# A four-block transformer kernel with its calls in a new order on every engine

## The chip, the cores and the metric

The kernel runs on one core of a Trainium2 chip. The core has five engines with a queue of instructions each, which they work through in order: TensorE (matrix products and transposes, PE in the profile, its weight loads PEld), VectorE (DVE), ScalarE (ACT), GpSimd (POOL) and SyncE (SP, which starts DMAs). They tell each other through semaphores when something is ready. The metric is the time of one execution on the device in microseconds.

## What is computed

Four sublayers follow each other, each with a residual and a layer norm behind it. x has 2 x 1024 rows of 128.

```python
x = _layernorm(x + _L0_attn_ref(x, ...))   # 16 heads of 8, rope, rms norm; pattern = (scores / 8)**2 * causal
x = _layernorm(x + _L0_ffn_ref(x, ...))    # silu(gate) * up, then down; inputs and weights quantized in blocks of 16
x = _layernorm(x + _L1_attn_ref(x, ...))   # gelu(x @ keys.T), divided by its norm, @ values
x = _layernorm(x + _L1_ffn_ref(x, ...))    # gelu(x @ w1 + b1) @ w2 + b2
```

The attention of the first sublayer has no softmax, so all earlier rows can be summed up in a state: a block of 128 rows takes its own pattern and what the state holds.

## The kernel before

The 1024 rows of each of the two batches are cut into 8 pieces of 128; a piece of both batches together is a pair, u = 0 to 7. All steps are small functions that take u, each of which belongs to one engine, waits on the semaphores of what it needs, issues one to some 30 instructions and raises a semaphore of its own name. Behind the functions of an engine stands the list of calls, some 200 for TensorE and ScalarE, 400 for VectorE and 110 for GpSimd, written out one after the other. Pairs overlap in these lists: while pair 5 is in the first sublayer, pair 2 is in the third.

The steps of one pair, in the order in which they need each other, with the engine: project (TensorE, q, k and v), bias_qk and bias_v (VectorE, read project's banks), square_qk (ScalarE), head_sums, head_inverse and scale_v (VectorE), turn_cos, turn_sin, turn_sum (VectorE, rope), transpose_qk (TensorE), copy_k and widen_q (ScalarE), scores0 and scores1 (TensorE, one for each batch), square0a to square1b (ScalarE, L819, the squares, which empty the banks of scores), causal0a to causal1b (GpSimd, L2046, an affine select that zeroes what lies above the diagonal: 32 in all), z_pattern (TensorE). multiply_feats and multiply_last (VectorE) make the features that add_state (TensorE) sums up in bank 0; take_state (VectorE, L1436) and turn_state (TensorE, L487) bring the state on, z_state (TensorE) uses it. Then z_scaled (VectorE), output_projection (TensorE, L496), ln1_in, ln1_sums, ln1_moments (VectorE), ln1_veps, ln1_root (GpSimd) and ln1_out (VectorE, L1320); the other norms have the same steps as ln2, ln3 and ln4, their sums on L1307. The second sublayer quantizes in nine calls of VectorE, amax, near, scale, inverse, divide, grid, add, subtract and out, as qx for its input and qh for its hidden values; qx_out feeds transpose_xq, gate and up (TensorE, L521), and qh_out (L1245) feeds transpose_h (TensorE, L531) and mlp_down. The third has transpose_x2, key_scores, gelu_scores and square_g (ScalarE), sum_squares, mean_squares and weigh_values (TensorE), g_root (GpSimd) and ln3_in (VectorE, L1550); the fourth has transpose_x3 (TensorE, L332), copy_x3 (ScalarE), ffn_up (L603), gelu_ffn (ScalarE), ffn_down, add_b2 (GpSimd) and ln4_in. qgu and qdown quantize the weights once.

PSUM has eight banks; bank 0 holds the state, and the seven others are shared by all TensorE steps. BANK gives the first bank of each call, BANKS the steps that take two or four, and PSUM_TURNS the order in which calls take them. From these bank_free builds the waits: a TensorE call waits until the readers of whatever held its banks before are done (FREED_BY). scores0 and scores1 take four banks each. The order of the work is thus what the lists say; nothing is decided at run time.

## Time and profile before

| what | value |
|---|---|
| time, median of 3 runs | 227.67 us (226.05 to 227.77) |
| span of the profiled execution | 223.8 us |
| TensorE busy | 199.3 us (89%) |
| VectorE busy | 191.9 us (86%) |
| ScalarE busy | 133.4 us (60%) |
| GpSimd busy | 83.2 us (37%) |

The profile is of one execution and counts from the first instruction to the last; the time of a run has some microseconds around that. TensorE's busy time includes what an instruction spends in its pipeline, so that neighbours overlap; what a call costs is read from its start to the start of the next. Idle time is printed in brackets with what ended it.

### The profile page before, as it was taken

How to read it: one execution, taken by the hardware profiler on the slowest of the kernel's cores; microseconds unless marked ns; L12 is line 12 of the kernel's file. 1: busy time of each engine (PE TensorE's matmuls, PEld its weight loads, DVE VectorE, ACT ScalarE, POOL GpSimd, SP SyncE). 2: the span in 40 equal slices, each digit the busy share in tenths (PEclk: the TensorE clock that was granted, in tenths of full speed). 3: DMA queues.
4: the chain of work that ended last, by engine and by line, in shares of the span. 5: the costliest groups of instructions: out<-in, count | busy, mean ns of one | idle time of the engine just before them, and what ended most of it. 6: DMA issues, size and time to landing. Idle time of an engine off the chain costs nothing.

```text
span 223.8 us, 5460 instructions
## 1 busy us (share of the span) xinstructions
PE 199.3 (89%) x1879; PEld 150.1 (67%) x1879; DVE 191.9 (86%) x516; ACT 133.4 (60%) x257; POOL 83.2 (37%) x124
## 2 busy tenths in 40 slices
PE   7456888979996999999899999899999999999990
PEld 7124256636764677597677978667879779897780
DVE  0699989989999999999999999998979999643444
ACT  0369589985572778787737782669135534563620
POOL 5005309039025043601870264054552043354251
PEclk9995899999999999999999999999999999999998
DMA  6930001010010000000000000000000000000001
GB/s 203 351 101 0 4 0 51 0 47 3 3 48 3 0 21 6 0 4 1 4 0 3 0 3 1 3 0 28 0 3 1 23 3 0 23 3 23 25 25 50
DMA packets 6075, 5.99 MB, mean 27 GB/s; under 512 B 1440, under 2 KB 5408, under 8 KB 6048
## 3 DMA queue, kind: packets, MB, share of 16 engines
q1 hardware_dynamic: 5184, 4.99, 7.0%
q10 hardware_dynamic: 864, 0.65, 0.9%
q8 instruction: 16, 0.26, 0.5%
q14 instruction: 11, 0.09, 0.1%
HBM read 4.58 MB, written 1.05 MB: 25 GB/s over the span
## 4 chain that ended last, share of the span: by engine, by line
PE 46%; DVE 21%; issue 17%; ACT 6%; POOL 5%; DMA 2%; ACTq 1%; POOLq 0%; DVEq 0%
PE psum L326 11%; PE psum L603 6%; PE psum L415 5%; PE psum L557 4%; PE psum L456 3%; PE psum L332 2%; ACT pat L819 2%; DVE x L1320 2%; POOL pat L2046 2%; DMA normw_sw<-in_nw_swap 2%; PE psum L366 2%; PE psum L531 2%; PE psum L521 2%; DVE h L1495 2%; DVE val L1223 1%
## 5 line engine op out<-in xcount | busy, mean ns | idle before, releaser
L2046 POOL TENSOR_SCALAR_AFFINE_SELECT pat<-pat 128x1024 f32<-128x1024 f32 x32 | 37.6, 1189 | 37.5 <-ACT pat L819 37.5
L819 ACT ACTIVATE pat<-psum 128x1024 f32<-128x1024 f32 x32 | 31.5, 1026 | 10.0 <-PE psum L415 10.0
L2009 POOL TENSOR_TENSOR ln_veps<-ln_mv,ln_eps 128x2 f32<-128x2 f32 x32 | 7.2, 228 | 75.4 <-DVE ln_mv L1314 75.2
L2014 POOL TENSOR_TENSOR ln_rstd<-ln_veps,minus_half 128x2 f32<-128x2 f32 x32 | 23.5, 741 | 1.4
L415 PE MATMUL psum<-q_wide,k_t 32*128 32x512 f32 x128 | 19.2, 669 | 4.3 <-ACT pat L819 3.0
L1320 DVE TENSOR_SCALAR x<-y,ln_mv,ln_rstd 128x128 f32<-128x128 f32 x48 | 17.8, 412 | 4.7 <-POOL ln_rstd L2014 4.5
L819 ACT ACTIVATE h<-psum,b_sb 128x256 f32<-128x256 f32 x32 | 12.5, 477 | 11.0 <-PE psum L603 11.0
L326 PEld LDWEIGHTS psum<-values,g 128*128 128x128 f32 x128 | 15.0, 192 | 2.0 <-issue 2.0
L326 PE MATMUL psum<-values,g 128*128 128x128 f32 x128 | 16.0, 278 | 0.0
L603 PE MATMUL psum<-x_t,w_sb 128*128 128x256 f32 x64 | 15.3, 382 | 0.5 <-ACT x_t L819 0.5
L326 PEld LDWEIGHTS psum<-w_sb,h 128*128 128x128 f32 x128 | 15.1, 192 | 1.0 <-issue 0.8
L326 PE MATMUL psum<-w_sb,h 128*128 128x128 f32 x128 | 15.7, 276 | 0.0
L456 PE MATMUL psum<-pat,v_wide 128*32 128x128 f32 x512 | 15.6, 274 | 0.0
L557 PE MATMUL psum<-x_t,keys 128*128 128x256 f32 x64 | 15.5, 385 | 0.0
L1410 DVE TENSOR_TENSOR feats<-qk,qk_next 128x1536 f32<-128x1536 f32 x8 | 14.8, 1852 | 0.0
L456 PEld LDWEIGHTS psum<-pat,v_wide 128*32 128x32 f32 x512 | 13.5, 110 | 1.3 <-issue 1.0
L819 ACT ACTIVATE q_wide<-psum,mask_q 128x256 f32<-128x256 f32 x32 | 12.6, 494 | 2.8 <-PE psum L377 2.8
L366 PE MATMUL psum<-wqkv,xt_in 128*128 128x384 f32 x32 | 12.5, 513 | 1.9 <-DMA xt_in<-in_x_t 1.7
L603 PEld LDWEIGHTS psum<-x_t,w_sb 128*128 128x128 f32 x64 | 11.6, 190 | 3.1 <-ACT x_t L819 0.9
L819 ACT ACTIVATE x_t<-psum 128x256 f32<-128x256 f32 x16 | 6.0, 385 | 12.6 <-PE psum L332 10.7
L557 PEld LDWEIGHTS psum<-x_t,keys 128*128 128x128 f32 x64 | 11.6, 190 | 2.1 <-ACT x_t L819 0.5
L2065 POOL TENSOR_TENSOR g_inv<-g_ms,minus_half 128x2 f32<-128x2 f32 x8 | 7.3, 916 | 14.8 <-ACT g_ms L819 14.8
(130 smaller groups left out, 482.0 us busy)
## 6 DMA issues: line engine op xcount, KB each, us to landing
xt_in<-in_x_t SPq DMA_DIRECT2D x8, 128.0 KB, 3.5
x_in<-in_x SPq DMA_DIRECT2D x8, 128.0 KB, 2.9
out_dram<-x SPq DMA_DIRECT2D x8, 128.0 KB, 1.7
w_sb<-in_w SPq DMA_DIRECT2D x2, 256.0 KB, 3.9
gu_raw<-in_w_gu ACTq DMA_DIRECT2D x1, 384.0 KB, 3.6
keys<-in_keys_t SPq DMA_DIRECT2D x1, 256.0 KB, 4.1
values<-in_vals SPq DMA_DIRECT2D x1, 256.0 KB, 4.4
wqkv<-in_w_qkv_t SPq DMA_DIRECT2D x1, 192.0 KB, 3.7
```

The source lines that it names most:

```text
L326: mm = pe.matmul(dst, stationary, moving, start=(n == 0), stop=(n == len(pairs) - 1))
L366: mm = pe.matmul(at("project", u, 2)[:, b, 0:3 * D], xt_in[u % AHEAD][:, b * P:(b + 1) * P], wqkv[:, :], start=True, stop=True)
L415: mm = pe.matmul(at(stage, u, 4)[:, gr, :], k_t[u % 2][own, b, :], q_wide[u % 2][own, b, :, :], start=True, stop=True)
L456: mm = pe.matmul(rows("z_state", u, b)[32 * gr:32 * gr + 32, :], v_wide[u % 2][:, b, gr, 32 * hh:32 * hh + 32], pat[u % 2][:, b, gr, hh * ...
L557: mm = pe.matmul(at("key_scores", u, 2)[:, n // 2, n % 2 * T:(n % 2 + 1) * T], keys[:, n * P:(n + 1) * P], x2_t[u % 2][:, :], start=True, ...
L603: mm = pe.matmul(at("ffn_up", u, 2)[:, n // 2, n % 2 * T:(n % 2 + 1) * T], w1_sb[:, n * P:(n + 1) * P], x3_t[:, :], start=True, stop=True)
L819: return nc.scalar.activation(dst, src, func, **kw)
L1320: op = dve.tensor_scalar(dst[:, b * D:(b + 1) * D], y[:, b * D:(b + 1) * D], ln.mv[:, b, 0:1], ln.rstd[:, b:b + 1], ALU.subtract, ALU.mult)
L1410: dve.tensor_tensor(feats[u % 2][:, :, :, :].rearrange("p w b (n d e) -> p (w b n) d e", d=ND, e=DH)[:, :, 1:, :], qk[u % 2][:, :, :].unsq ...
L2014: pool.tensor_tensor(ln.rstd[:, :], ln.veps[:, :], minus_half[:, :], ALU.pow)\
L2046: pool.affine_select(out=part, in_=part, compare_op=ALU.is_ge, fill=0.0, base=0, pattern=[[0, 2 * HG], [1, P]], channel_multiplier=-1).the ...
L2065: pool.tensor_tensor(g_inv[:, :], g_ms[:, :], minus_half[:, :], ALU.pow)\
```

## The change

All four lists of calls are written in a new order, with the same calls in each. BANK and PSUM_TURNS are new to fit it. Of the tables a line each:

```diff
-    "scores1": (2, 3, 1, 1, 2, 2, 1, 2),
+    "scores1": (1, 3, 3, 1, 1, 3, 3, 1),
```

Three waits are added, all on VectorE:

```diff
             def qdown_divide(u):
+                dve.wait_ge(q_gu.step, QUANT_STEPS)
                 quant_divide(q_down, u, down_raw[:, :])
...
                 dve.wait_ge(s[ln.name + "_sums"], u + 1)
                 wait(dve, ln.name + "_veps", u - 1)
+                wait(dve, ln.name + "_out", u - 1)
                 for b in range(B):
...
             def qh_divide(u):
+                if u == 0:
+                    dve.wait_ge(q_down.step, QUANT_STEPS)
                 quant_divide(q_h, u, flat_h)
```

The first place is the start of the program. TensorE before, from project(0) on (xt_in0 is pair 0's input; L366 is project, L377 transpose_qk, L415 scores0 and scores1, L473 and L478 add_state, L332 transpose_rq):

```order
L366 MATMUL psum<-wqkv,xt_in0 128x384 x2
L366 MATMUL psum<-wqkv,xt_in1 128x384 x2
L377 MATMUL psum<-ident,qk0 128x128 x4
L366 MATMUL psum<-wqkv,xt_in2 128x384 x2
L415 MATMUL psum<-q_wide0,k_t0 128x512 x4
L377 MATMUL psum<-ident,qk1 128x128 x4
L473 MATMUL psum<-feats0,v_sc0 32x128 x8
L478 MATMUL psum<-last0,v_sc0 128x64 x2
L332 MATMUL psum<-ident,rq_wide 128x128 x2
L415 MATMUL psum<-q_wide0,k_t0 128x512 x4
L366 MATMUL psum<-wqkv,xt_in3 128x384 x2
```

TensorE now, the same stretch, where the lines of TensorE have moved up by one:

```order
L365 MATMUL psum<-wqkv,xt_in0 128x384 x2
L365 MATMUL psum<-wqkv,xt_in1 128x384 x2
L365 MATMUL psum<-wqkv,xt_in2 128x384 x2
L376 MATMUL psum<-ident,qk0 128x128 x4
L414 MATMUL psum<-q_wide0,k_t0 128x512 x4
L376 MATMUL psum<-ident,qk1 128x128 x4
L414 MATMUL psum<-q_wide0,k_t0 128x512 x4
L472 MATMUL psum<-feats0,v_sc0 32x128 x8
L477 MATMUL psum<-last0,v_sc0 128x64 x2
L365 MATMUL psum<-wqkv,xt_in3 128x384 x2
```

project(2) has moved ahead of transpose_qk(0), scores1(0) ahead of add_state(0), and transpose_rq(0) to behind project(3).

VectorE before, from turn_sin(0) on (ssum is head_sums, v_raw bias_v, qk turn_sum, rms2 head_inverse, qk_raw bias_qk, rope_a turn_cos, rope_b turn_sin):

```order
L1377 TENSOR_TENSOR rope_b<-qk_raw0,sinw 128x256 x2
L1350 TENSOR_REDUCE ssum<-sq 128x64
L1341 TENSOR_TENSOR v_raw0<-psum,bqkv 128x256
L1389 TENSOR_TENSOR qk0<-rope_a,rope_b 128x512
L1357 RECIPROCAL rms20<-ssum 128x64
L1333 TENSOR_TENSOR qk_raw1<-psum,bqkv 128x2x2x128
L1219 RECIPROCAL qgu_inv<-qgu_near 128x48
L1365 TENSOR_TENSOR rope_a<-qk_raw1,cosw 128x512
L1377 TENSOR_TENSOR rope_b<-qk_raw1,sinw 128x256 x2
L1341 TENSOR_TENSOR v_raw1<-psum,bqkv 128x256
```

VectorE now, the same stretch:

```order
L1378 TENSOR_TENSOR rope_b<-qk_raw0,sinw 128x256 x2
L1334 TENSOR_TENSOR qk_raw1<-psum,bqkv 128x2x2x128
L1390 TENSOR_TENSOR qk0<-rope_a,rope_b 128x512
L1218 RECIPROCAL qgu_inv<-qgu_near 128x48
L1342 TENSOR_TENSOR v_raw0<-psum,bqkv 128x256
L1351 TENSOR_REDUCE ssum<-sq 128x64
L1366 TENSOR_TENSOR rope_a<-qk_raw1,cosw 128x512
L1378 TENSOR_TENSOR rope_b<-qk_raw1,sinw 128x256 x2
L1342 TENSOR_TENSOR v_raw1<-psum,bqkv 128x256
```

head_sums(0) has moved behind four other calls, and head_inverse(0) out of the stretch.

The second place is about two thirds into the program, around qh_out(4) and transpose_h(4). VectorE before, with qh_out(4) as the row that writes hq (state_t is take_state(6), y1 ln1_in(6), the L1307 pair ln3_sums(2)):

```order
L1427 TENSOR_TENSOR z_t<-psum,rq_t0 128x256
L1240 SCALAR_TENSOR_TENSOR val<-mag,val 128x704
L1307 BN_STATS ln3_stats<-y3 128x6 x2
L1245 TENSOR_TENSOR hq<-val,qh_scale 128x704
L1436 TENSOR_TENSOR state_t<-psum,mask_s 128x384
L1443 SCALAR_TENSOR_TENSOR y1<-x_in2,psum 128x256
```

VectorE now, around the same call (v_sc1 is scale_v(7), the L1307 pair ln4_sums(0)):

```order
L1428 TENSOR_TENSOR z_t<-psum,rq_t0 128x256
L1239 SCALAR_TENSOR_TENSOR val<-mag,val 128x704
L1399 TENSOR_TENSOR v_sc1<-v_raw1,rms21 128x256
L1244 TENSOR_TENSOR hq<-val,qh_scale 128x704
L1307 BN_STATS ln4_stats<-x40 128x6 x2
L1490 SCALAR_TENSOR_TENSOR h<-th,psum 128x704
```

ln3_sums(2), and with it ln3_in(2), has moved from ahead of qh_out(4) to behind it, ln4_sums(0) too, and take_state(6) from behind it to ahead. TensorE before, around transpose_h(4), which is L531 (L511 is gate(5), L487 turn_state(6), L521 up(5), L568 sum_squares(3), x31 transpose_x3(1), L496 output_projection(6)):

```order
L496 MATMUL psum<-wo,z_t 128x128 x2
L511 MATMUL psum<-wgu,xq_t1 128x352 x2
L531 MATMUL psum<-ident,hq 128x128 x6
L487 MATMUL psum<-ident,state_t 128x128 x3
L521 MATMUL psum<-wgu,xq_t1 128x352 x2
L568 MATMUL psum<-g_sq,ones 32x256 x4
L332 MATMUL psum<-ident,x31 128x128 x2
```

TensorE now, around the same call, L530 (L576 is mean_squares(2), L414 scores0(7)):

```order
L510 MATMUL psum<-wgu,xq_t1 128x352 x2
L486 MATMUL psum<-ident,state_t 128x128 x3
L520 MATMUL psum<-wgu,xq_t1 128x352 x2
L576 MATMUL psum<-mean_of,g_sum 128x2 x2
L331 MATMUL psum<-ident,x31 128x128 x2
L530 MATMUL psum<-ident,hq 128x128 x6
L414 MATMUL psum<-q_wide1,k_t1 128x512 x4
L495 MATMUL psum<-wo,z_t 128x128 x2
```

turn_state(6), up(5) and transpose_x3(1) have moved ahead of transpose_h(4), and output_projection(6) behind it. The end of TensorE's list changes so:

```diff
             ffn_down(4)
             sum_squares(7)
+            ffn_up(5)
+            mean_squares(7)
             weigh_values(7)
-            mean_squares(7)
             transpose_x3(6)
-            ffn_up(5)
+            ffn_down(5)
             ffn_up(6)
             transpose_x3(7)
-            ffn_down(5)
             ffn_up(7)
             ffn_down(6)
             ffn_down(7)
```

## Rows read from the trace of the kernel before

**Rows 1.** The page: span, and the granted clock in 40 slices of 5.6 us.

```profile
span 223.8 us, 5460 instructions
...
PEclk9995899999999999999999999999999999999998
```

**Rows 2.** Busy time by stretch: stretch, length, then PE, PEld, DVE, ACT, POOL, clock.

```profile
30.00:66.00 36.00, 32.26 (x363) 21.08 (x363) 34.09 (x84) 27.69 (x55) 13.97 (x14) 1.00 0.09 24
66.00:146.00 80.00, 75.89 (x800) 57.85 (x801) 79.03 (x202) 53.76 (x102) 30.07 (x40) 1.00 0.01 3
146.00:190.00 44.00, 43.80 (x374) 35.45 (x372) 41.03 (x123) 22.04 (x43) 18.16 (x31) 1.00 0.02 7
```

**Rows 3.** Timeline around transpose_h(4): start, duration, engine, instruction [idle time before, ended by].

```profile
143.50 0.70 PE L496 MATMUL psum<-wo,z_t 128*128 128x128 f32 x4
...
144.03 1.35 PE L511 MATMUL psum<-wgu,xq_t 128*128 128x352 f32 x4
144.14 0.48 DVE L1307 BATCH_NORM_STATS2 ln_stats<-y 128x6 f32<-128x128 f32 x2
144.54 0.88 DVE L1245 TENSOR_TENSOR hq<-val,qh_scale 128x704 f32<-128x704 f32 x1
145.33 0.56 DVE L1436 TENSOR_TENSOR state_t<-psum,mask_s 128x384 f32<-128x384 f32 x1
145.47 0.64 PEld L531 LDWEIGHTS psum<-ident,hq 128*128 128x128 f32 x6 [0.65 <-DVE hq L1245]
...
146.18 0.49 PE L487 MATMUL psum<-ident,state_t 128*128 128x128 f32 x3
...
146.51 1.35 PE L521 MATMUL psum<-wgu,xq_t 128*128 128x352 f32 x4
...
147.79 0.42 PE L568 MATMUL psum<-g_sq,ones 128*32 128x256 f32 x4
```

**Rows 4.** Timeline of VectorE: its four waits for other engines up to 51 us.

```profile
10.78 0.75 DVE L1350 TENSOR_REDUCE ssum<-sq 128x64 f32<-128x576 f32 x1 [0.57 <-ACT sq L819]
...
25.75 0.42 DVE L1341 TENSOR_TENSOR v_raw<-psum,bqkv 128x256 f32<-128x256 f32 x1 [0.36 <-PE psum L366]
...
34.01 0.69 DVE L1333 TENSOR_TENSOR qk_raw<-psum,bqkv 128x512 f32<-128x512 f32 x1 [0.87 <-PE psum L366]
...
50.47 0.42 DVE L1341 TENSOR_TENSOR v_raw<-psum,bqkv 128x256 f32<-128x256 f32 x1 [0.71 <-PE psum L366]
```

**Rows 5.** Timeline of TensorE in the front; last, the page's group of ScalarE's squares.

```profile
15.56 1.14 PE L415 MATMUL psum<-q_wide,k_t 32*128 32x512 f32 x8 [1.09 <-DVE v_raw L1341]
...
21.77 2.09 PE L415 MATMUL psum<-q_wide,k_t 32*128 32x512 f32 x8
23.79 1.92 PE L366 MATMUL psum<-wqkv,xt_in 128*128 128x384 f32 x4
...
L819 ACT ACTIVATE pat<-psum 128x1024 f32<-128x1024 f32 x32 | 31.5, 1026 | 10.0 <-PE psum L415 10.0
```

**Rows 6.** Timeline of VectorE, twice; L1320's min/median/max; the page's group of selects.

```profile
51.41 1.47 DVE L1320 TENSOR_SCALAR x<-y,ln_mv,ln_rstd 128x128 f32<-128x128 f32 x2
...
158.27 1.31 DVE L1235 SCALAR_TENSOR_TENSOR qx_val<-qx_mag,qx_val 128x256 f32<-128x256 int32 x1
...
L1320 DVE TENSOR_SCALAR x<-y,ln_mv,ln_rstd x48: 249/343/1160, 39.0 to 209.7; 128x128 f32<-128x128 f32 x48
...
L2046 POOL TENSOR_SCALAR_AFFINE_SELECT pat<-pat 128x1024 f32<-128x1024 f32 x32 | 37.6, 1189 | 37.5 <-ACT pat L819 37.5
```

**Rows 7.** Timeline near the end of the program, TensorE and VectorE.

```profile
202.85 0.64 PE L568 MATMUL psum<-g_sq,ones 128*32 128x256 f32 x8 [0.42 <-ACT g_sq L819]
...
206.88 0.61 DVE L1550 SCALAR_TENSOR_TENSOR y<-psum,g_inv,x 128x128 f32<-128x128 f32 x2 [1.29 <-POOL g_inv L2065]
...
207.53 0.49 DVE L1307 BATCH_NORM_STATS2 ln_stats<-y 128x6 f32<-128x128 f32 x2
...
208.36 1.99 PE L603 MATMUL psum<-x_t,w_sb 128*128 128x256 f32 x8 [0.53 <-ACT x_t L819]
```

More of the change, by code:

```diff
@@ L666, in _ @@
             gate(1)
+            output_projection(2)
             transpose_h(0)
             up(1)
-            mlp_down(0)
-            transpose_rq(3)
+            transpose_last(3)
             scores0(4)
             z_state(3)
+            mlp_down(0)
+            scores1(4)
+            project(6)
+            z_pattern(3)
+            transpose_qk(5)
+            turn_state(3)
+            transpose_x2(0)
             transpose_last(4)
-            z_pattern(3)
-            scores1(4)
+            transpose_feats(4)
@@ L676, in _ @@
+            key_scores(0)
+            project(7)
             transpose_rq(4)
[L677 removed]
             transpose_h(1)
[L679 removed]
+            add_state(4)
+            mlp_down(1)
+            scores0(5)
             output_projection(3)
[L681 to L686 removed]
             transpose_xq(2)
[L688 removed]
+            weigh_values(0)
@@ L701, in _ @@
-            sum_squares(1)
-            add_state(5)
-            turn_state(4)
-            output_projection(4)
-            transpose_h(2)
-            mean_squares(1)
-            transpose_feats(5)
-            transpose_xq(3)
-            transpose_qk(6)
-            transpose_last(5)
+            z_pattern(4)
+            transpose_feats(5)
+            turn_state(4)
+            sum_squares(1)
+            weigh_values(1)
+            transpose_xq(3)
+            output_projection(4)
+            transpose_rq(5)
@@ L726, in _ @@
-            key_scores(2)
+            z_pattern(5)
+            transpose_feats(6)
+            scores1(6)
+            output_projection(5)
+            ffn_down(0)
+            transpose_last(6)
+            transpose_h(3)
+            add_state(6)
+            transpose_x2(2)
+            transpose_qk(7)
+            turn_state(5)
             mlp_down(3)
             transpose_xq(4)
-            transpose_feats(6)
-            transpose_qk(7)
-            transpose_last(6)
+            key_scores(2)
@@ L743, in _ @@
-            z_pattern(6)
-            transpose_xq(5)
-            transpose_feats(7)
-            output_projection(6)
             gate(5)
-            transpose_h(4)
             turn_state(6)
             up(5)
+            mean_squares(2)
+            transpose_x3(1)
+            transpose_h(4)
+            scores0(7)
+            output_projection(6)
+            mlp_down(4)
             sum_squares(3)
-            transpose_x3(1)
-            mlp_down(4)
-            scores0(7)
+            scores1(7)
@@ L1592, in _ @@
             turn_sin(0)
+            bias_qk(1)
+            turn_sum(0)
+            qgu_inverse(0)
+            bias_v(0)
             head_sums(0)
-            bias_v(0)
-            turn_sum(0)
-            head_inverse(0)
-            bias_qk(1)
-            qgu_inverse(0)
             turn_cos(1)
@@ L1620, in _ @@
[L1620 to L1638 removed]
+            head_inverse(2)
@@ L1639, in _ @@
+            z_scaled(0)
+            qdown_inverse(0)
+            turn_sin(3)
+            turn_cos(3)
+            multiply_feats(2)
+            scale_v(2)
+            qgu_subtract(0)
+            turn_sum(3)
+            ln1_in(0)
+            bias_v(4)
+            ln1_sums(0)
+            bias_qk(4)
+            ln1_moments(0)
+            head_sums(3)
+            take_state(1)
+            head_inverse(3)
+            turn_sin(4)
+            qgu_out(0)
             multiply_last(2)
-            bias_v(4)
@@ L1727, in _ @@
-            bias_v(6)
-            qx_divide(2)
-            head_sums(5)
-            qx_grid(2)
-            ln2_out(0)
+            qx_grid(2)
+            bias_qk(7)
+            multiply_last(5)
+            qx_add(2)
+            turn_sin(6)
+            scale_v(5)
+            turn_cos(6)
+            qx_subtract(2)
+            ln2_in(1)
+            bias_v(7)
+            qx_out(2)
+            ln2_sums(1)
+            turn_sum(6)
+            ln2_moments(1)
             ln1_in(3)
-            multiply_feats(4)
@@ L1796, in _ @@
+            ln2_moments(2)
+            qh_divide(3)
             ln1_out(4)
-            qh_inverse(3)
-            take_state(5)
+            turn_sum(7)
+            qh_grid(3)
+            z_scaled(5)
             qx_amax(4)
-            qh_divide(3)
             qx_near(4)
             qx_scale(4)
+            qh_add(3)
+            ln3_moments(1)
+            qh_subtract(3)
+            qx_inverse(4)
+            qh_out(3)
             ln2_out(2)
-            qh_grid(3)
-            turn_sum(7)
```

965 lines of the change are left out of this document (460 added, 505 removed).

## The prediction

> **What bounds the kernel now.** I read the page first, for the span and the slices, then the busy time by stretch, then the timeline at the places where one engine hands over to another. The span is 223.8 us; the granted clock is below full in two slices near the start and, but for the first and last, nowhere else [rows 1]. By stretch, VectorE is busy for 79.03 of the 80 us from 66 to 146, TensorE for 75.89; from 146 to 190 it is the other way round, TensorE 43.80 of 44 and VectorE 41.03 [rows 2]. So two engines share the bound. The handover can be seen in one place: qh_out(4) on VectorE starts at 144.54 and takes 0.88, and the weight load of transpose_h(4) on TensorE starts at 145.47, after 0.65 us of idle time that ended on exactly that result [rows 3]. Up to here TensorE, where it stopped, mostly waited for the quantization chain of VectorE; from here on it has work in hand nearly all the time. The time of the kernel is therefore, to a good approximation, (when VectorE has done its queue through qh_out(4)) + (the TensorE work that stands from transpose_h(4) on) + the closing chain. A new order changes the time if it changes what stands ahead of that pair on either engine, or how long VectorE stood waiting on the way there.
>
> Four of VectorE's waits for other engines lie in the first 51 us: head_sums(0) for ScalarE's square (0.57), bias_v(3) for project(3) (0.36), bias_qk(4) for project(4) (0.87) and bias_v(5) for project(5) (0.71) [rows 4]: 2.51 us together. Behind them the queue is full, so each delays everything after it.
>
> **The change part by part.** No instruction is added or taken away; every engine has the same calls. So the sum has a term for the crossing, one for the front, one for the tail, and the price of the three waits.
>
> *The crossing.* I compared the calls that stand ahead of qh_out(4) on VectorE in the two orders. Only before has ln3_in(2), ln3_sums(2), ln4_sums(0) and ln4_moments(0) there; only the changed order has take_state(6). ln3_in is two operations and took 0.61 [rows 7]; the pair of L1307 takes 0.48, and there are two such pairs; take_state takes 0.56 [rows 3]. Leaving ln4_moments out as the smallest, VectorE has 0.61 + 0.48 + 0.48 - 0.56 = 1.0 us less to do before qh_out(4). On TensorE, up(5), turn_state(6) and transpose_x3(1) now stand ahead of transpose_h(4), and output_projection(6) behind it. From one start to the next up costs 1.28 (146.51 to 147.79), turn_state 0.33 (146.18 to 146.51), the two transposes of transpose_x3 two thirds of its three, 0.22, and output_projection 0.53 (143.50 to 144.03) [rows 3]. So 1.28 + 0.33 + 0.22 - 0.53 = 1.3 us of TensorE work moves from behind the handover to ahead of it, into time in which TensorE waited anyway. Term one: 1.0 + 1.3 = 2.3 us gained. Its lower bound is 0, if TensorE itself comes so late that it no longer waits there.
>
> *The front.* On VectorE head_sums(0) goes behind bias_qk(1), turn_sum(0), qgu_inverse(0) and bias_v(0), which have their inputs and together last longer than the 0.57 for which it waited, so that wait is gone. On TensorE project(2) goes ahead of transpose_qk(0), and scores1(0) ahead of add_state(0). Before, scores0(0) started at 15.56, having waited for bias_v(1) to free its banks; without the 0.57 that comes to 15.0, and it ends at 16.1. Two squares of 1.03 each free banks 1 to 4 for scores1(0), which can start near 18.2 and not at 21.77; it ends near 19.3, its own two squares near 21.4, and project(3), whose banks they free, can start there and not at 23.79 [rows 5]. This lead of 2.4 us is more than any of the three later waits of VectorE for project. So the full 2.5 us could be saved; that is the upper bound. The lower bound is set by the clock. In the slice from 16.8 to 22.4 the granted clock was half [rows 1], the lower level of 1.2 GHz, after TensorE had waited with little to do until 15.56; there scores1(0) took 2.09 where scores0(0) at 2.4 GHz took 1.14 [rows 5]. TensorE idles about as long in the changed front, so I expect the low stretch again, and it now lies under scores1(0), add_state(0), project(3) and scores0(1), of which each second one is waited for: two times the 0.95 that scores1(0) lost, or 1.9 us. I take half of it: term two is 2.5 - 1.0 = 1.5 us, with 0.6 and 2.5 as its ends.
>
> *The tail.* In before TensorE still waited 0.42 for square_g(7) ahead of sum_squares(7), and 0.53 for copy_x3(6) ahead of ffn_up(6) [rows 7]. Now ffn_down(5) stands between transpose_x3(6) and ffn_up(6), which covers the second; the first stays where it is. In return transpose_x3(7) is followed at once by ffn_up(7), whose input a ScalarE copy must first bring: a wait like that for copy_x3(6), 0.53 again. Term three is therefore 0, between a loss of 0.5 and a gain of 0.5.
>
> *The three waits.* Each is a wait of VectorE for an earlier instruction of its own queue. In qdown_divide it is for qgu_out(0), several calls ahead, in qh_divide(0) for qdown_out(0), two calls ahead, and in norm_moments(u) for the output of the pair before. The rest of VectorE's queue stands behind the waiting call, and TensorE and GpSimd behind that; but the calls that lie between the two cover the wait, so I price it at 0. Without cover it costs about 0.1: the L1307 pair at 207.53 depends on the call just ahead of it, and starts after that call's end at 206.88 + 0.61 [rows 7], while the independent call at 144.54 starts 0.08 before the end of its neighbour [rows 3]. Taken for all 28 norm_moments from the second pair on, that would be 28 x 0.12 = 3.4 us, the other end; only ln4_moments(7), which now follows ln4_out(6) directly, has no cover.
>
> **The sum.** 2.3 + 1.5 + 0 = 3.8 us. The profiled execution would go from 223.8 to 220.0; the median of the runs, 227.67, is 3.9 us above the span, which I leave as it is: 223.9 us.
>
> **The rivals.** *A, the forecast*: both leads hold, 223.9, with 222.0 to 225.4 as its own range. *D, more of it*: the front keeps its 2.5 us, and fewer of the port waits described under C fall into the new order; five in place of nine would save 4 x 0.88 = 3.5 us of VectorE time, of which I let two thirds reach the end: 223.9 - 1.0 - 2.3 = 220.6. For it speaks that nothing in the changed order needs these waits; against it, that nothing avoids them on purpose. *B, no change to be seen*: the low clock costs the front 1.9 us, leaving 0.6, and TensorE is late at the crossing, so that only VectorE's 1.0 us remains of term one: 227.7 - 1.6 = 226.1. For it speaks that ScalarE too is busy 27.69 of 36 us from 30 to 66 [rows 2] and does its calls in order; against it, the lead of scores1(0) and project(3).
>
> *C, slower*: VectorE held behind GpSimd's selects. An operation of VectorE took longer by most of a select when it began just after one: I count nine such, the first ln1_out(1) at 51.41, a pair of 1.47 where one of the pair has a median of 0.343, the last qx_add(6) at 158.27, 1.31 [rows 6]. At some 0.88 over the usual each, that is 7.9 us, and as there are 32 selects [rows 6], fewer than a third of them hit. The changed order draws quantization and normalization calls closer together and moves the selects against them. If two thirds hit, 21 at 0.88 cost 18.5 us, 10.6 more than now: 227.7 - 3.8 + 10.6 = 234.5. It decides from where the hits cost 3.8 + 2.3 us more, at about 16 of the 32. The Trainium skill (SBUF — State Buffer, Who interferes with whom) calls this a lock: of a GpSimd operation that reads SBUF and a VectorE operation with two inputs there, the one that issues second is blocked entirely until the first ends. By that rule any such overlap costs, and a kernel that brings more of them comes out slower; the trace agrees with the size of one case (0.88 beside a select of 1.19) and shows that few selects cause one.
>
> **How the numbers follow.** A 0.47, D 0.15, B 0.25, C 0.13. The predicted time is A's, 223.9. About 1% is what a measurement of this kernel can tell from no change, which is 225.4 to 229.9. Faster is A and D, 0.62; within 1% is B, 0.25; slower is C, 0.13. The range leaves out C and the fast edge of D (0.05): from 219.0 to 228.5.
>
> **What would show it.** In the changed profile scores1(0) starts near 18.2 and project(3) near 21.4; VectorE has no idle time ahead of head_sums(0), and none of the three waits for project. qh_out(4) ends near 143, and transpose_h(4) starts on it or less than 1 us later. TensorE is busy all the time from there to about 214. The prediction is wrong if ScalarE's squares, and no longer VectorE, end TensorE's waits between 28 and 66; if the low clock comes twice; or if more than nine of VectorE's operations are drawn out beside selects.

## The result, and the profile after

The changed kernel takes 230.64 us (median of 4 runs, 229.89 to 231.53), the kernel before 226.86 beside it (225.91 to 227.77). That is slower by 3.8 us, where 3.8 us less were forecast, and outside the range of 219.0 to 228.5. The ratio is 1.021, with a 95% interval of 1.015 to 1.026; it leaves out the two slower runs of the kernel before (227.67 and 227.77), and by the two medians it would be 1.017. The profiled execution of the changed kernel spans 228.2 us against 223.8 [rows 1].

The page of the changed kernel, span and granted clock in 40 slices of 5.7 us:

```profile
span 228.2 us, 5461 instructions
...
PEclk9975599999999999999999999999999999999998
```

The low stretch is there again [rows 1], but it starts earlier, at 14.7 us, and lasts 13.65 us; in the kernel before it began at 17.7 and lasted 6.83. Busy time by stretch, in the columns of [rows 2]:

```profile
12.00:30.00 18.00, 13.84 (x116) 6.67 (x116) 13.87 (x27) 12.53 (x25) 4.80 (x5) 0.62 0.06 19
30.00:66.00 36.00, 29.15 (x341) 18.97 (x334) 35.59 (x80) 27.20 (x53) 12.89 (x13) 1.00 0.05 16
66.00:146.00 80.00, 75.89 (x802) 56.82 (x800) 77.30 (x192) 51.69 (x98) 36.16 (x40) 1.00 0.02 7
146.00:190.00 44.00, 43.81 (x359) 34.99 (x358) 42.57 (x120) 23.83 (x44) 14.62 (x22) 1.00 0.02 4
```

From 66 us on TensorE is exactly as busy as before, 75.89 of 80 and 43.8 of 44 us. By this count the loss lies ahead of 66: from 12 to 30 the mean clock is 0.62 and VectorE stands idle for 4.1 of 18 us; from 30 to 66 TensorE does 29.15 us of work where it did 32.26 [rows 2]. Behind 66 TensorE's idle time is as long as before, but it lies in other places.

TensorE in the front, as in [rows 5]: scores0(0), scores1(0), project(3) and scores0(1) (the lines of TensorE have moved up by one):

```profile
14.57 1.99 PE L414 MATMUL psum<-q_wide,k_t 32*128 32x512 f32 x8 [2.58 <-DVE v_raw L1342]
...
19.00 2.09 PE L414 MATMUL psum<-q_wide,k_t 32*128 32x512 f32 x8 [1.40 <-ACT pat L818]
...
23.34 2.90 PE L365 MATMUL psum<-wqkv,xt_in 128*128 128x384 f32 x4 [0.19 <-ACT pat L818]
26.17 2.09 PE L414 MATMUL psum<-q_wide,k_t 32*128 32x512 f32 x8
```

scores1(0) did come 2.8 us earlier than before, but at 1.2 GHz both scores of pair 0 take 2 us, and project(3), which was to start at 21.4, starts at 23.34 and takes 2.90. VectorE's next call by then is bias_qk(3), which reads it; further down are turn_cos(2) and turn_sin(2):

```profile
26.28 0.69 DVE L1334 TENSOR_TENSOR qk_raw<-psum,bqkv 128x512 f32<-128x512 f32 x1 [4.13 <-PE psum L365]
...
28.01 0.68 DVE L1366 TENSOR_TENSOR rope_a<-qk_raw,cosw 128x512 f32<-128x512 f32 x1
...
28.69 0.76 DVE L1378 TENSOR_TENSOR rope_b<-qk_raw,sinw 128x256 f32<-128x256 f32 x2
```

So the four short waits of [rows 4], 2.51 us, have become one for project(3) of 4.13 us, and one of 0.24 for project(5). VectorE's new list has a part in this. turn_cos(2) and turn_sin(2) read what bias_qk(2) wrote at 20.30 and need nothing of project(3); with head_sums(2), scale_v(1) and turn_sum(2) they stood ahead of bias_qk(3) before, and stand behind it now.

One of the new places of idle time lies around 90 us. ScalarE (first three rows), then TensorE's mlp_down(1) and VectorE's ln2_in(1):

```profile
88.22 1.28 ACT L818 ACT_TABLE_LOAD   x1
89.52 1.02 ACT L818 ACTIVATE g<-psum 128x1024 f32<-128x1024 f32 x1
90.44 0.81 ACT L818 ACTIVATE hq_t<-psum 128x768 f32<-128x768 f32 x1
...
91.39 1.57 PE L325 MATMUL psum<-wdown,hq_t 128*128 128x128 f32 x12 [1.17 <-ACT hq_t L818]
...
93.00 0.42 DVE L1534 TENSOR_TENSOR y<-psum,x 128x256 f32<-128x256 f32 x1 [1.48 <-PE psum L325]
```

ScalarE loads the function table of the gelu ahead of gelu_scores(0), the first gelu. The load is in both kernels; before, ScalarE had to wait for key_scores(0) at that point anyway:

```profile
84.03 1.28 ACT L819 ACT_TABLE_LOAD   x1
86.23 1.02 ACT L819 ACTIVATE g<-psum 128x1024 f32<-128x1024 f32 x1 [0.91 <-PE psum L557]
```

Now key_scores(0) is done by then, and copy_h(1), which TensorE needs, stands behind gelu_scores(0) and no longer ahead of it.

At the crossing qh_out(4) and transpose_h(4) no longer meet:

```profile
149.39 0.88 DVE L1244 TENSOR_TENSOR hq<-val,qh_scale 128x704 f32<-128x704 f32 x1
...
150.18 1.35 PE L520 MATMUL psum<-wgu,xq_t 128*128 128x352 f32 x4
...
151.88 0.69 PEld L530 LDWEIGHTS psum<-ident,hq 128*128 128x128 f32 x6
151.98 0.82 PE L530 MATMUL psum<-ident,hq 128*128 128x128 f32 x6
```

qh_out(4) starts 4.85 us later than in [rows 3], transpose_h(4) 6.4 us later, and not because of qh_out(4): TensorE came to it from other work, without a stop.

### The profile page after: what moved, and what is told of

It reads as the page before. It is cut to its first block, busy times and chain, and to the rows that moved or that the text cites. A ratio compares the mean times of both kernels' runs of the same rounds, so it can differ in the third digit from the quotient of the medians.

```text
span 228.2 us, 5461 instructions
## 1 busy us (share of the span) xinstructions
PE 203.4 (89%) x1879; PEld 152.1 (67%) x1879; DVE 196.3 (86%) x516; ACT 133.2 (58%) x257; POOL 88.4 (39%) x124
## 4 chain that ended last, share of the span: by engine, by line
PE 52%; DVE 18%; issue 9%; ACT 6%; POOL 1%; DVEq 0%; POOLq 0%; ACTq 0%
PE psum L325 14%; PE psum L602 6%; PE psum L556 5%; PE psum L414 4%; DVE x L1321 3%; PE psum L520 3%; PE psum L331 3%; PE psum L455 2%; DVE feats L1411 2%; PE psum L387 2%; PE psum L510 2%; PE psum L567 2%; PE psum L530 2%; ACT pat L818 1%; ACT q_wide L818 1%
## 5 line engine op out<-in xcount | busy, mean ns | idle before, releaser
L2049 POOL TENSOR_SCALAR_AFFINE_SELECT pat<-pat 128x1024 f32<-128x1024 f32 x32 | 41.8, 1329 | 32.9 <-ACT pat L818 32.9
L818 ACT ACTIVATE pat<-psum 128x1024 f32<-128x1024 f32 x32 | 31.8, 1023 | 14.8 <-PE psum L414 14.7
L2012 POOL TENSOR_TENSOR ln_veps<-ln_mv,ln_eps 128x2 f32<-128x2 f32 x32 | 9.2, 292 | 58.5 <-DVE ln_mv L1315 58.5
L414 PE MATMUL psum<-q_wide,k_t 32*128 32x512 f32 x128 | 21.0, 727 | 6.4 <-ACT pat L818 3.3
L1321 DVE TENSOR_SCALAR x<-y,ln_mv,ln_rstd 128x128 f32<-128x128 f32 x48 | 19.9, 457 | 3.7 <-POOL ln_rstd L2017 3.7
L2068 POOL TENSOR_TENSOR g_inv<-g_ms,minus_half 128x2 f32<-128x2 f32 x8 | 6.3, 788 | 29.4 <-ACT g_ms L818 29.4
L365 PE MATMUL psum<-wqkv,xt_in 128*128 128x384 f32 x32 | 13.3, 546 | 1.5 <-DMA xt_in<-in_x_t 1.2
L1411 DVE TENSOR_TENSOR feats<-qk,qk_next 128x1536 f32<-128x1536 f32 x8 | 13.9, 1740 | 0.0
L325 PE MATMUL psum<-wdown,hq_t 128*128 128x128 f32 x96 | 12.2, 277 | 1.2 <-ACT hq_t L818 1.2
```

The lines of the kernel that those rows point to most:

```text
L325: mm = pe.matmul(dst, stationary, moving, start=(n == 0), stop=(n == len(pairs) - 1))
L365: mm = pe.matmul(at("project", u, 2)[:, b, 0:3 * D], xt_in[u % AHEAD][:, b * P:(b + 1) * P], wqkv[:, :], start=True, stop=True)
L414: mm = pe.matmul(at(stage, u, 4)[:, gr, :], k_t[u % 2][own, b, :], q_wide[u % 2][own, b, :, :], start=True, stop=True)
L818: return nc.scalar.activation(dst, src, func, **kw)
L1321: op = dve.tensor_scalar(dst[:, b * D:(b + 1) * D], y[:, b * D:(b + 1) * D], ln.mv[:, b, 0:1], ln.rstd[:, b:b + 1], ALU.subtract, ALU.mult)
L1411: dve.tensor_tensor(feats[u % 2][:, :, :, :].rearrange("p w b (n d e) -> p (w b n) d e", d=ND, e=DH)[:, :, 1:, :], qk[u % 2][:, :, :].unsq ...
```

## The experiments

Kernels called after_... are the changed kernel with an edit, before_... the kernel before with one. Times are medians, ratios are to the kernel before on the same chip. The granted clock of the kernel before differs from run to run by itself (mean 0.964 to 0.991), and its times spread from 224.1 to 229.6 us; where a steady clock matters, the kernels with throw-away matmuls are compared with each other. The three kernels called ..._light leave out most of the masking (see below).

| kernel | median us | ratio [95%] |
|---|---|---|
| after_warm | 228.61 | 1.0125 [0.9999, 1.0251] |
| before_warm | 227.00 | 0.9995 [0.9923, 1.0066] |
| after_warm2 | 227.63 | 1.0073 [1.0035, 1.0110] |
| after_warm2_gelu | 226.08 | 1.0025 [0.9990, 1.0060] |
| before_warm2 | 225.04 | 0.9940 [0.9907, 0.9974] |
| after_gelu | 229.12 | 1.0191 [1.0134, 1.0248] |
| after_early | 235.07 | 1.0388 [1.0303, 1.0472] |
| after_all | 229.28 | 1.0173 [1.0119, 1.0227] |
| before_front | 227.15 | 1.0024 [0.9971, 1.0077] |
| before_front_warm | 228.88 | 1.0102 [1.0049, 1.0154] |
| before_cross | 230.83 | 1.0201 [1.0127, 1.0275] |
| before_warm2_cross | 225.15 | 0.9949 [0.9913, 0.9985] |
| before_waits | 226.02 | 1.0036 [0.9990, 1.0082] |
| after_light | 223.41 | 0.9904 [0.9840, 0.9969] |
| before_light | 219.16 | 0.9717 [0.9628, 0.9805] |
| before_front_light | 220.74 | 0.9742 [0.9693, 0.9791] |

### The clock, and the table of the gelu

The program's own keep_warm, a 128 x 128 product of zeros into unused columns of bank 0, is called in TensorE's idle time; keep_warm_in is the same into another bank that is free at that place.

```diff
             project(0)
+            keep_warm(2)
             project(1)
             project(2)
+            keep_warm(2)
             transpose_qk(0)
+            keep_warm(5)
             scores0(0)
             transpose_qk(1)
+            keep_warm(3)
             scores1(0)
```

> The changed kernel with 12 more of the throw-away matmuls that TensorE runs at the very start, put into its idle time in the front: 2 ahead of project(1), 2 ahead of transpose_qk(0), 5 ahead of scores0(0), 3 ahead of scores1(0). Theory clock (the stretch at 1.2 GHz, 13.65 us long in the changed kernel and 6.83 us before, costs the 3 us that TensorE is behind at 42 us): the low stretch goes or falls to 6.83 us, project(3) takes about 1.9 and not 2.90, and the time falls from 230.6 by 3 to 4 us to about 227. Theory order (the new order of calls loses the time by waits that would be there at any clock): the clock rises and the time stays above 229.5.

> The kernel before with 13 throw-away matmuls in TensorE's idle time in the front: 3 ahead of project(1), 5 ahead of transpose_qk(0), 2 ahead of scores0(0), 1 ahead of transpose_qk(1), 2 ahead of add_state(0). Theory clock: half of the low stretch is here to be won, so 1 to 2 us, about 225.3. Theory order: no difference that can be measured, 226.9.

TensorE in after_warm: scores0(0), scores1(0), project(3).

```profile
14.47 1.14 PE L414 MATMUL psum<-q_wide,k_t 32*128 32x512 f32 x8 [1.43 <-DVE v_raw L1346]
...
18.10 1.14 PE L414 MATMUL psum<-q_wide,k_t 32*128 32x512 f32 x8 [1.23 <-ACT pat L822]
...
21.50 1.53 PE L365 MATMUL psum<-wqkv,xt_in 128*128 128x384 f32 x4 [1.09 <-ACT pat L822]
```

At 2.4 GHz the front runs as the prediction had drawn it, scores1(0) at 18.10 (18.2) and project(3) at 21.50 (21.4). Yet only some 2 us came of it, and the interval is wide: the page of that kernel has a low stretch of 6.83 us a little later, where TensorE waits again (slices 28 to 40 us).

```profile
PEclk9999976999999999999999999999999999999998
```

before_warm brought nothing that can be measured; its profiled execution had 3.41 us at half clock at 13 us and 3.41 more at 71. So more idle places were filled, in the changed kernel up to 34 us, in the kernel before up to 72, each like this one:

```diff
+            bank_free(pe, "z_state", 0)
+            keep_warm_in(7, 2)
             z_pattern(0)
```

The table load was taken apart with one instruction at ScalarE's start:

```diff
             act.wait_ge(ld["const"], 48)
+            act.wait_ge(s["cleared"], 1)
+            act_op(gelu_first[:, :], x3_t[:, 0:1], ACT.Gelu)
```

> The changed kernel with one more ScalarE instruction at its start, a gelu of one column, so that the function table of the gelu is loaded at 8 us, where ScalarE waits anyway, and not at 88.22 ahead of gelu_scores(0). Theory table: copy_h(1), which stands behind gelu_scores(0), comes 1.28 us earlier, the 1.33 us for which mlp_down(1) waits and the 1.56 for which VectorE's ln2_in(1) waits go, and the time falls by 1.0 to 1.5 us (0.5 to 0.7%). Theory hidden: something else is late by as much, and less than 0.3 us is gained.

> The changed kernel with the throw-away matmuls in the front, 12 more of them between 24 and 34 us (ahead of z_pattern(0), transpose_qk(2), add_state(1) and scores1(1)), where the low stretch came in the run with the first ones alone, and the gelu table loaded at the start. If the clock costs the changed kernel what its time at 1.2 GHz suggests: no low stretch before the end, and 2 us less than with the first matmuls alone, another 1.4 for the table: about 225.5. If its order of calls costs the time at any clock: 227 or more.

> The changed kernel with all throw-away matmuls up to 34 us and without the gelu at the start. Theory table: at a steady clock the load in the open costs what mlp_down(1) waits, so this is 1.1 to 1.4 us slower than the same kernel with the gelu (226.1), 227.2 to 227.5. Theory hidden: 226.1 to 226.5.

> The kernel before with throw-away matmuls in all its longer idle times up to 72 us: 3 ahead of project(1), 11 ahead of transpose_qk(0), 2, 1 and 2 behind, as in the first such run, 3 ahead of scores0(1), 4 ahead of scores1(1), 4 ahead of scores0(3), 6 ahead of transpose_rq(3). Theory clock: the runs of the kernel before spread from 224.1 to 228.4 by the clock alone, so all runs now come near the lower end, 224.0 to 224.8, 0.8% faster in the median. Theory order: at the full clock it is 2 to 3 us faster than the changed kernel with the same treatment.

after_gelu alone: ScalarE's start, then mlp_down(1) and ln2_in(1).

```profile
3.70 1.28 ACT L819 ACT_TABLE_LOAD   x1 [3.70 <-issue]
...
90.92 1.57 PE L326 MATMUL psum<-wdown,hq_t 128*128 128x128 f32 x12
...
92.53 0.42 DVE L1537 TENSOR_TENSOR y<-psum,x 128x256 f32<-128x256 f32 x1
```

Both waits, 1.17 and 1.48 us, are gone, and no second load follows. In the total it cannot be told (1.019 after 1.021); the profiled execution has 13.65 us at the low clock as before, now in two pieces. With the throw-away matmuls it can: after_warm2 227.63, after_warm2_gelu 226.08, 1.5 us. That the first load now comes earlier has no part in this: scores0(3) starts at 47.66 without the gelu and at 48.08 with it. So the theory of the table holds, and that of the clock in its direction; the first matmuls alone brought 2 us and not 3 to 4. The page of after_warm2_gelu has no low slice left but the last:

```profile
PEclk9999999999999999999999999999999999999997
```

The twelve runs of after_warm2_gelu lie between 225.97 and 227.00, those of before_warm2 between 224.78 and 225.51. The loss of 3.8 us can now be divided up, though not sharply. The clock costs the changed kernel 230.64 - 227.63 = 3.0 us and the kernel before 226.74 - 225.04 = 1.7 (226.74 is its median beside before_warm2), a difference of 1.3; the table load 1.5; the orders themselves, 226.08 against 225.04, 1.0. Together 3.8. By the ratios, which compare with the kernel before on the same chip, the whole is 2.06% or 4.7 us, of which the clock is 1.7 (3.0 against 1.4), the table 1.1 and the orders 1.9. Three of the twelve runs of after_warm2, the profiled one among them, took 229.4 to 229.5 us and had the lowest mean clock, 0.988; the profiled one has a low stretch of 3.41 us at 48. And the throw-away matmuls seem to cost something themselves: without them the kernel before has runs of 224.1 to 224.9 us at a mean clock of 0.987 to 0.991, most of them less than any of before_warm2 (224.78), which has 36 throw-away matmuls (after_warm2_gelu has 24).

before_warm2 has the lowest median of the kernels that mask the whole pattern, 0.6% under the kernel before with an interval of 0.3 to 0.9%.

### The front alone

```diff
             project(0)
             project(1)
+            project(2)
             transpose_qk(0)
-            project(2)
             scores0(0)
             transpose_qk(1)
+            scores1(0)
             add_state(0)
-            transpose_rq(0)
-            scores1(0)
             project(3)
```

This is the kernel before with TensorE's front as above, ScalarE's, GpSimd's and VectorE's first calls in a matching order, and banks for it.

> The kernel before with the front alone changed, as in the changed kernel up to project(3) and scores0(1): head_sums(0) behind bias_v(0), project(2) ahead of transpose_qk(0), scores1(0) ahead of add_state(0), ScalarE's squares and VectorE's first 20 calls in that order; all behind is the old order. Theory front (the term of the prediction): 1.5 us faster (0.6 to 2.5), and with the longer low stretch of the clock at least 0. Theory clock: the low stretch comes earlier and twice as long, as in the changed kernel, and the kernel is 1 to 2 us slower than before.

> The same, with the throw-away matmuls in the front's idle time (2, 2, 5 and 3, as in the changed kernel with them), so that the low clock stays away until 24 us. Theory front: 1.5 to 2.5 us faster than before, near 223.5, the best so far, since the lead of project(3) (21.5 against 23.8) now meets the old order behind it. Theory later waits: the lead is lost by 42 us to VectorE's and ScalarE's queues, and the time is within 0.5% of before.

> The kernel before with the front alone changed, and GpSimd's selects cut to one head of eight (the rest of the pattern unmasked), to set beside the kernel before with the same cut (219.16, ratio 0.972). Theory collision: the 1.7 us that turn_sin(2) lost beside a select go, so that the front is worth the predicted 1.5 to 2.5 us: 216.7 to 217.7, ratio 0.961 to 0.965. Theory VectorE-bound: VectorE is busy 17.6 of the 18 us from 12 to 30 in the kernel before, so TensorE's lead is worth only VectorE's own waits there (0.57 + 0.36): 218.2 to 219.2, ratio 0.967 to 0.972.

before_front: 1.002, no gain that can be measured, although project(3) started at 21.41 and not at 23.79. One of VectorE's calls was drawn out there, turn_sin(2), 0.75 without a collision, beside a select that now comes earlier:

```profile
20.41 2.49 DVE L1374 TENSOR_TENSOR rope_b<-qk_raw,sinw 128x256 f32<-128x256 f32 x2
```

before_front_warm was slower still, and not for the clock alone: five of its runs at a mean clock of 0.986 to 0.987 took 226.5 to 227.6 us, where the kernel before took 224.3 to 224.7 at that clock. Its profiled execution (230.97 us; its runs lie between 226.5 and 231.1) has the same collision, and TensorE's turn_state(0) waits 3.51 us for VectorE's take_state(0). But the collision alone does not seem to eat up a gain: before_front_light, without it, is at 0.974 where before_light is at 0.972 (by the two intervals, a gain of up to some 0.8% is not excluded). In its trace, project(3) on TensorE, then bias_v(3), which reads it, and the wait of turn_state(0) on VectorE:

```profile
22.52 1.53 PE L363 MATMUL psum<-wqkv,xt_in 128*128 128x384 f32 x4 [1.09 <-ACT pat L816]
...
25.88 0.41 DVE L1338 TENSOR_TENSOR v_raw<-psum,bqkv 128x256 f32<-128x256 f32 x1
...
27.40 0.55 PE L484 MATMUL psum<-ident,state_t 128*128 128x128 f32 x3 [1.91 <-DVE state_t L1433]
```

project(3) is done at 24.05 and lies in its banks for 1.8 us until VectorE, which has not stopped since 20 us, comes to it. This execution is not the front at its best: the clock was low from 14.3 to 17.7, and VectorE waited 1.09 us for square_qk(1) at 19.52. The clearer case is before_warm2, the old order at 2.4 GHz, project(3) and bias_v(3):

```profile
22.42 1.56 PE L366 MATMUL psum<-wqkv,xt_in 128*128 128x384 f32 x4
...
25.15 0.41 DVE L1361 TENSOR_TENSOR v_raw<-psum,bqkv 128x256 f32<-128x256 f32 x1
```

Here too project(3) is done, at 23.98, 1.2 us before VectorE comes to it without having waited, and VectorE is busy for all 18 us from 12 to 30. An earlier project(3) has nothing to win there. So the theory that VectorE bounds the front holds in the traces; the times alone would not settle it.

In the changed kernel the order behind the front was tried as well. scores1(1) and output_projection(0), which stand behind add_state(1) there and ahead of it in the kernel before, were moved back:

```diff
             transpose_qk(2)
+            scores1(1)
+            output_projection(0)
             add_state(1)
             transpose_feats(1)
-            scores1(1)
             transpose_last(1)
             project(4)
-            output_projection(0)
```

> The changed kernel with scores1(1) and output_projection(0) moved back ahead of add_state(1) on TensorE, as they stand in the kernel before, square1a(1) and square1b(1) ahead of copy_feats(1) on ScalarE, and ln1_in(0) behind multiply_feats(2) on VectorE. The clock is left alone. Theory front order: ln1_in(0), at 40.12 in the changed kernel, starts near 36, and 1 to 2 us are gained at the end. Theory clock first: the low clock's 4.2 us wait of bias_qk(3) stands ahead of all this, only the 0.9 us for which ln1_in(0) waits can go, and 0.9 us or less is gained.

> The changed kernel with all three edits: the throw-away matmuls in the front, scores1(1) and output_projection(0) ahead of add_state(1), the gelu table loaded at the start. If the three causes are what makes the changed kernel slower, the gains add up: 1.8 (as the matmuls alone gave) + 2.75 (the wait of ln1_in(0) that was left in that run) + 1.3 = 5.9 us at most, so 225 to 226.5 us where the changed kernel takes 230.6, about level with the kernel before. If what lies behind 42 us (GpSimd's selects, TensorE's later waits) makes it slower, the time stays above 227.5.

Neither brought the hoped-for gain. after_early is 1.8% slower than the changed kernel: in its profiled execution (235.8 us; its runs lie between 231.9 and 237.6) TensorE stood 3.26 us ahead of scores1(1) (its bank was held by transpose_qk(2)), and the clock was low for 10.2 and then for another 13.65 us. after_all, the three edits together, is at 229.28, no better than after_warm. VectorE in after_all, bias_v(4):

```profile
41.02 0.43 DVE L1348 TENSOR_TENSOR v_raw<-psum,bqkv 128x256 f32<-128x256 f32 x1 [2.35 <-PE psum L365]
```

The wait of ln1_in(0) for output_projection(0), 2.67 us in after_warm, fell to 0.61, and bias_v(4), four calls on, waited 2.35 for project(4), which the edit had pushed back. That settles nothing on the order; it shows a wait that moved on.

### The crossing alone

Four calls of VectorE go behind qh_out(4), and transpose_h(4) behind up(5).

```diff
-            ln4_sums(0)
...
-            ln4_moments(0)
-            ln3_in(2)
...
-            ln3_sums(2)
             qh_out(4)
+            ln4_sums(0)
+            ln4_moments(0)
+            ln3_in(2)
+            ln3_sums(2)
```

> The kernel before with the crossing alone changed: ln4_sums(0), ln4_moments(0), ln3_in(2) and ln3_sums(2) moved from ahead of qh_out(4) to behind it on VectorE (0.61 + 0.48 + 0.48 and a little), transpose_h(4) moved behind turn_state(6) and up(5) on TensorE (0.33 + 1.28). Theory crossing (as in the prediction: the time is VectorE's queue through qh_out(4) plus TensorE's from transpose_h(4) on): 1.6 + 1.6 = 3.2 us faster, 1.4%. Theory TensorE-bound (TensorE loses only 4 us in the 80 us from 66 to 146, and only the 0.65 and 0.9 us of idle time close to this place can be won): 0 to 0.7 us faster, 0.3% at most.

before_cross is 2% slower, 230.83 us, where both theories had it level or faster. TensorE's transpose_feats(7) in its profiled execution (233.31 us; its runs begin at 229.27):

```profile
147.64 1.94 PE L385 MATMUL psum<-ident,feats 128*128 128x128 f32 x8 [3.76 <-DVE y L1547]
```

L1547 is ln3_in(2), one of the four calls that were moved: it frees a bank that transpose_feats(7) takes. So this was another mechanism, and the try was repeated with calls that free no bank there, on before_warm2, the kernel with the steady clock.

```diff
             z_scaled(6)
+            take_state(6)
             qh_subtract(4)
-            ln3_sums(2)
+            ln1_in(6)
             qh_out(4)
-            take_state(6)
-            ln1_in(6)
+            ln4_sums(0)
+            ln4_moments(0)
+            ln3_sums(2)
...
             gate(5)
-            transpose_h(4)
             turn_state(6)
             up(5)
+            transpose_h(4)
```

> The kernel just named with the crossing changed: ln4_sums(0), ln4_moments(0) and ln3_sums(2) behind qh_out(4) on VectorE, take_state(6) and ln1_in(6) ahead of it, transpose_h(4) behind turn_state(6) and up(5) on TensorE. VectorE has 1.2 us less and 0.97 more ahead of qh_out(4), TensorE 1.6 us more ahead of transpose_h(4). Theory crossing (the prediction's): 1.6 + 0.2 = 1.8 us faster. Theory TensorE-bound: only the 0.65 us of idle time ahead of transpose_h(4) can go, 0 to 0.6 us.

225.15 against 225.04: nothing, where the theory of the prediction said 1.8 us. TensorE in that kernel, transpose_h(4) and sum_squares(3):

```profile
146.43 0.82 PE L528 MATMUL psum<-ident,hq 128*128 128x128 f32 x6
147.77 0.64 PE L565 MATMUL psum<-g_sq,ones 128*32 128x256 f32 x8 [0.52 <-DVE h L1506]
```

transpose_h(4) waits for nothing now, and TensorE stops 0.52 us two calls later for another result of VectorE; before it stopped 0.65 ahead of transpose_h(4) [rows 3].

### The three waits, and the selects

before_waits has the three waits of the change, in the old order.

> The kernel before with the three added waits alone, in its old order. Theory waits cost nothing (the calls between cover them): no difference, within 0.3%. Theory waits cost: up to 28 x 0.12 = 3.4 us, 1.5%, which would be most of the loss.

1.0036 with an interval that holds 1: no cost that can be measured, and 1.5% is excluded, though not 0.8% (1.9 us). The trace settles more: every norm_moments starts either some 0.08 us before the end of the call ahead of it or, where that is its own sums, 0.03 behind that end, and in the kernel before, without the waits, it is the same. In the changed kernel three have no cover, ln4_moments(5), (6) and (7), where the prediction named one. The last, behind ln4_out(6):

```profile
223.33 0.59 DVE L1321 TENSOR_SCALAR x<-x,ln_mv,ln_rstd 128x128 f32<-128x128 f32 x2
224.05 0.25 DVE L1315 BATCH_NORM_AGGREGATE ln_mv<-ln_stats 128x2 f32<-128x6 f32 x2
```

It starts 0.13 us after that call's end, some 0.2 later than with cover; the two others do the same. The selects were cut to one head of eight, in three kernels (before_front_light above is one of them):

```diff
-                part = pat[u % 2][:, b, 2 * half:2 * half + 2, :].rearrange("p g (h n) -> p (g h) n", n=P)
+                part = pat[u % 2][:, b, 2 * half, 0:P]
```

> The changed kernel with GpSimd's selects cut to one head of the eight that each handles, so that the rest of the pattern stays unmasked: each select falls from 1.3 us to some 0.3. Theory selects (11 drawn-out operations of VectorE cost 9.6 us here, 9 cost 7.9 before, and the difference of 1.7 us is most of the loss): with the same edit in both kernels the gap of 3.8 us falls to 2 or less. Theory clock: both gain alike, some 5 us, and the gap stays at 3 to 4 us.

> The kernel before with the selects cut to one head of eight, the rest of the pattern unmasked. VectorE's 7.9 us of drawn-out operations go, of which half to two thirds reaches the end: 226.9 - 4 to 5, about 222. Theory selects: the gap to the changed kernel with the same edit is 2 us or less; theory clock: 3 to 4 us.

The gap stays: 223.41 - 219.16 = 4.2 us, and the runs of the two kernels do not overlap (222.19 to 226.28, 218.93 to 220.27). Selects at their full size cost both kernels some 3%, but not the difference between them. The page's group of selects, of the changed kernel, after_light and before_light:

```profile
L2049 POOL TENSOR_SCALAR_AFFINE_SELECT pat<-pat 128x1024 f32<-128x1024 f32 x32 | 41.8, 1329 | 32.9 <-ACT pat L818 32.9
```

```profile
L2049 POOL TENSOR_SCALAR_AFFINE_SELECT pat<-pat 128x128 f32<-128x128 f32 x32 | 16.5, 537 | 38.0 <-ACT pat L818 38.0
```

```profile
L2046 POOL TENSOR_SCALAR_AFFINE_SELECT pat<-pat 128x128 f32<-128x128 f32 x32 | 11.4, 368 | 45.1 <-ACT pat L819 45.1
```

## Why the prediction was wrong

**The picture of one crossing failed first.** The prediction read a 0.65 us stop ahead of transpose_h(4) as the point where the bound passes from VectorE to TensorE, and took the time as VectorE's queue up to it plus TensorE's behind it. Its own row spoke against that: with TensorE busy for 75.89 of the 80 us ahead of it [rows 2], a shift of work there could fill no more than the 4.1 us of idle time in the whole stretch, and at that place no more than the 0.65. The two engines hand work to each other all the time, and a stop that is closed in one place opens at the next handover, as the 0.52 of before_warm2_cross shows. **Of term one, 2.3 us, no run shows anything**: where its picture was tried without a side effect it gave 0 for 1.8 (225.15 against 225.04). The reading of the lists was right, VectorE has those calls less ahead of qh_out(4); it came to it 4.85 us later all the same. The lower bound had been named ("0, if TensorE itself comes so late"), and in the changed kernel that is also what happened: TensorE reached transpose_h(4) without a stop.

**Term two, 1.5 us, had the right picture of TensorE and the wrong worth.** The starts of scores1(0) and project(3) came out within 0.1 us once the clock was high, in part by luck: scores0(0) came 0.5 us earlier than the 15.0 of the working, and its squares freed the banks 0.4 later. The lead of 2.4 us was not one of the order: the 23.79 of before was a start behind half a clock, and at 2.4 GHz the old order starts project(3) at 22.42 (before_warm2), so that 0.9 is left. Two steps behind them failed. One is the price of the clock, put at 1.9 us at most on the assumption that the stretch would be as long as before; it lasted 13.65 us in place of 6.83, and it costs this kernel 3.0 us in all, the kernel before 1.7. "I expect the low stretch again" was right, and TensorE did idle about as long, 5.1 us from 10 to 24 where it had been 5.7. That as much idle time brings as short a stretch did not follow: it lies in other places in the new front (2.58 us in one piece ahead of scores0(0), where [rows 5] has 1.09), and what that does to the length was not asked. Why the stretch was longer stays open; before, too, has 2.73 us of idle time in one piece, ahead of transpose_qk(0). Under the low clock VectorE stood still, with ready calls behind bias_qk(3), as shown above. The other is the step from TensorE's lead to VectorE's waits: the prediction let the lead pay for all four waits, 2.51 us. With the front alone in the old order no gain reached the end: VectorE, with its queue full, came to project(3) 1.8 us after it was done.

**What no step had** is the table load, 1.1 to 1.5 us. It is in the trace of before, hidden under a wait of ScalarE for key_scores(0). The prediction asked of every edit which work hides it, but only for the instructions of the calls; an instruction that stands in no call was not moved along in the working. The Trainium skill (ScalarE: Activation LUTs, What ACT_TABLE_LOAD costs) gives 1283 ns for the load and 1380 more for a drain with every change of set. The trace agrees with the first, 1.28 us; of the second there is no sign here, gelu_scores(0) starts 0.02 us after the load ends.

**The rest.** Term three, the tail, was right within its bounds: the wait for square_g(7) is gone, that for copy_x3 is 0.47 at ffn_up(7) (0.53 was said), and TensorE is without a longer stop until 216.7. The three waits at 0 were right but for the three ln4_moments without cover. Of the rivals, C named the right sign for the wrong reason. Of what was to show the prediction wrong, two things came: squares of ScalarE end three of TensorE's eight waits between 28 and 66 (but also three of six in the kernel before, so that this sign told nothing), and by my count eleven of VectorE's calls are drawn out, not nine. The second does not make the difference between the kernels, as the two light ones show: a collision with a select was a loss in both. The rule that the prediction cited for C from the Trainium skill (SBUF — State Buffer, Who interferes with whom) is borne out in the single case, 2.49 us for turn_sin(2) in before_front, and still decided nothing.

**What stays open** is the last 1.0 to 1.9 us between the orders at a steady clock. In after_warm2_gelu TensorE starts z_pattern(0) at 25.25, in before_warm2 at 27.17; scores0(3), with nearly the same work ahead of it, starts at 48.08 in the one and 47.01 in the other. The lead turns into a deficit between 25 and 40 us, where the changed order puts scores1(1) behind add_state(1), which waits for multiply_feats(1). That is read from the traces alone; the two kernels that were to show it only moved the wait. Nor are the parts sure to add up: after_light and before_light have a low stretch of 3.41 us each in their profiled executions, so that no difference in the clock is to be seen, and are still 4.2 us apart.

## What to carry to other kernels

A stop of one engine for another is not the place where the bound changes hands; before work is moved across it, compare the gain with the idle time that the other engine has in that stretch, since no more than that can be filled. A lead on one engine is worth only the waits of the engine behind it, and nothing where that one's queue is full. When calls are put in a new order, follow what stands between them too, function-table loads above all, and see where TensorE's idle time comes to lie: here 36 throw-away matmuls in it were worth 1.7 us in the old order, and 24 of them 3.0 in the new one.

## What the runs showed of the hardware

The table load that lay in the open held up the engines that waited behind it (1.17 us on TensorE, 1.48 on VectorE for a load of 1.28), and one gelu at the start removed it: in after_gelu the table loaded at 3.70 us also serves the squares, copies and tanh behind it, since no second load follows.

Most of the spread between runs of one program lies here in TensorE's clock. With the idle places filled, the profiled executions of before_warm2 and after_warm2_gelu show 2.4 GHz up to the tail, and their twelve runs lie within 0.3 and 0.5%, where those of the kernel before beside them spread over 1.7 and 1.9%. Where idle time was left the stretch came back: at 31 us in after_warm, at 71 in before_warm, at 48 in after_warm2.

Selects of one size took 537 ns in the mean in the changed order and 368 in the old one (1329 and 1189 for the full size [rows 6]). Most of the small ones take 0.29 us in both; the mean is raised by eight in the changed order, up to 2.37 us, and six in the old one, up to 1.09. Each of these overlaps with an operation of VectorE on two inputs. That such an overlap lengthens the select as well is read from this alone; no run takes it apart.
